# Scales of a two-layer recurrence: weight bounds from self-products on TensorE, scales computed on all partitions, the second layer's low parts cut in 256-column pieces

**Profile.** One profiled execution on the slowest core, in us unless ns is written; L12 is line 12 of the kernel. 1 busy time (PEld: TensorE's weight loads), 2 busy tenths in 40 slices (PEclk: granted clock), 3 DMA queues, 4 the chain that ended last, 5 costly groups with the idle time before them and its releaser, 6 DMA issues.

```text
span 357.2 us, 23335 instructions; the slowest of 8 cores (356.4 to 357.2 us)
## 1 busy us (share of the span) xinstructions
PE 328.8 (92%) x10002; PEld 308.5 (86%) x10002; DVE 263.4 (74%) x1293; ACT 248.5 (70%) x1198; POOL 116.6 (33%) x330
## 2 busy tenths in 40 slices
PE   2476857999999999999999999999999999999996
PEld 1135647999999999999999999999999999998974
DVE  1686878998897977777777777777777777667743
ACT  4665664777677777777777777777777777776742
POOL 2000312334333333333333333333333333333311
PEclk9998887999999999999999999999999999999998
DMA  7994000000000001000100000000000000001000
GB/s 183 288 333 144 2 2 3 6 32 7 4 34 6 33 5 36 4 33 6 34 5 34 6 33 5 35 5 33 6 5 33 7 34 4 34 6 34 4 34 31
DMA packets 5431, 14.11 MB, mean 39 GB/s; under 512 B 720, under 2 KB 976, under 8 KB 5328
## 3 DMA queue, kind: packets, MB, share of 16 engines
q1 hardware_dynamic: 5328, 12.62, 11.1%
HBM read 8.43 MB, written 4.19 MB: 35 GB/s over the span
## 4 chain that ended last, share of the span: by engine, by line
PE 84%; DVE 7%; ACT 4%; issue 2%; DMA 2%; SPq 0%; POOLq 0%; POOL 0%; DVEq 0%; ACTq 0%
PE acc L377 29%; PE acc L367 26%; PE acc L347 15%; PE acc L349 8%; PE acc L343 3%; DMA w_in<-wz 2%; DVE w_lo_in L754 1%; DVE z L797 1%; DVE arg L810 1%; DVE x_peak_parts L666 1%; ACT squares L501 1%; PE acc L470 1%; ACT h L574 1%; ACT gate L568 0%; DVE w_lo_rec L754 0%
## 5 line engine op out<-in xcount | busy, mean ns | idle before, releaser
L797 DVE TENSOR_REDUCE z<-acc 128x32 f32<-128x64 f32 (+1 forms) x389 | 94.6, 244 | 69.1 <-PE acc L377 48.5
L347 PE MATMUL acc<-x_parts,w_hi_in 128*128 128x128 f16 (+1 forms) x768 | 117.9, 240 | 0.0
L367 PE MATMUL acc<-h_parts,w_in 128*128 128x16 f16 x2816 | 110.3, 169 | 1.1 <-ACT h_parts L608 0.6
L377 PE MATMUL acc<-h_parts,w_in 128*128 128x32 f16 x2816 | 107.8, 176 | 0.4 <-issue 0.2
L349 PE MATMUL acc<-x_parts,w_lo_in 128*128 128x64 f16 (+1 forms) x768 | 108.1, 204 | 0.0
L948 POOL TENSOR_TENSOR x_leaked<-h,leak 128x64 f32<-128x64 f32 x127 | 42.5, 335 | 190.2 <-DVE h_parts L818 190.2
L367 PEld LDWEIGHTS acc<-h_parts,w_in 128*128 128x128 f16 x2816 | 92.9, 96 | 5.9 <-ACT h_parts L608 3.4
L377 PEld LDWEIGHTS acc<-h_parts,w_in 128*128 128x128 f16 x2816 | 89.8, 96 | 1.0 <-issue 0.3
L347 PEld LDWEIGHTS acc<-x_parts,w_hi_in 128*128 128x128 f16 x768 | 70.7, 98 | 2.2
L349 PEld LDWEIGHTS acc<-x_parts,w_lo_in 128*128 128x128 f16 x768 | 70.8, 98 | 0.0
L568 ACT ACTIVATE gate<-z 128x32 f32<-128x32 f32 x256 | 50.9, 201 | 28.4 <-DVE z L797 14.0
(11 more groups left out here) (102 smaller groups left out, 281.5 us busy)
## 6 DMA issues: line engine op xcount, KB each, us to landing
out<-outs SPq DMA_DIRECT2D x15, 256.0 KB, 2.3
x_in<-x SPq DMA_DIRECT2D x5, 512.0 KB, 18.7
w_rec<-wh SPq DMA_DIRECT2D x4, 512.0 KB, 11.5
x_in<-x SPq DMA_DIRECT2D x6, 256.0 KB, 9.7
w_in<-wz SPq DMA_DIRECT2D x2, 512.0 KB, 6.4
w_in<-wx SPq DMA_DIRECT2D x2, 512.0 KB, 12.4
out<-outs SPq DMA_DIRECT2D x1, 192.0 KB, 1.9
out<-outs SPq DMA_DIRECT2D x1, 64.0 KB, 1.5
```

The lines of the kernel that those rows point to most:

```text
L347: nc.tensor.matmul(acc, w_hi[layer][W_IN][:, k, cols], x_parts[:, :, :, k, :], start=False, stop=False, skip_group_check=True)
L367: mm = nc.tensor.matmul(acc[:, 0, at, :], w_rec(layer, step, 1)[:, k, g * P:(g + 1) * P], h_parts[layer][:, k, 0, :], start=first and step ...
L377: mm = nc.tensor.matmul(acc[:, :, at, :], w_rec(layer, step, 0)[:, k, g * P:(g + 1) * P], h_parts[layer][:, k, :, :], start=False, stop=k ...
L797: nc.vector.tensor_reduce(z[layer][:, of(ks), :], acc(chunk), AXIS.X, ALU.add).then_inc(z_made[layer], 1)
```

**Starting point.**

| what | value |
|---|---|
| time, median of 3 runs | 359.38 us |
| the profiled execution, its own time | 358.94 us |
| its span on the slowest core | 357.2 us |
| PE (TensorE) busy | 328.8 us, 92% |
| DVE (VectorE) busy | 263.4 us, 74% |
| ACT (ScalarE) busy | 248.5 us, 70% |
| chain that ended last | PE 84%, DVE 7%, ACT 4%, issue 2%, DMA 2% |

**Computes.**

```python
def layer0(x, h, W, b, alpha):          # Wh = W[:, :512], Wz = W[:, 512:]
    gate = sigmoid(h @ Wh.T + x_t @ Wz.T + b)
    h = tanh(h * (1 - alpha) + gate * x_t)
x = x + layer0(x, cond, W, b, alpha)
def layer1(x, h, Wx, Wh, b):
    h = tanh(x_t @ Wx + b + h @ Wh)
x = x + layer1(x, cond, Wx, Wh, b)
```

**Patch.** The bound of a weight matrix is now the trace of the sum of its blocks' products with themselves: 16 products of 128x128 blocks (the upper halves of the float32 words, read as bfloat16 with a stride) add up in PSUM, VectorE sums the diagonal through a mask, and a product with a constant matrix puts the mean on every partition. The exponent arithmetic is then done on all partitions, so nothing is spread back. The initial state is bounded by its peak and both layers' first states are made at the start. The second layer's self-products run in slots 0 and 1. Its low parts are cut in 16 pieces of 256 columns in slots 1 to 7, where 8 pieces of 512 were cut in slots 4 to 7; its high parts are rounded from slot 1 on, where it was slot 3. The filling products of TensorE are counted anew.

```diff
-W_PARTS, W_PIECES = 2, 4
+ROWS = 7
+ROOT_FROM = 201
+PEAK_FROM = 134 + BIAS
+GUARDS = (2.0 ** (2 * (ROOT_FROM - BIAS - MOST) - BIAS), 2.0 ** (PEAK_FROM - BIAS - MOST - BIAS))
+BOTH = 2 * BIAS
+W_PARTS, W_PIECES, CUT_PIECES = 2, 4, 8
...
-ROUNDS = (0, 0, 0, 2, 1, 2, 1, 2)
-CUTS = ((0, 0), (0, 0), (0, 0), (0, 0), (1, 1), (1, 1), (1, 1), (1, 1))
+ROUNDS = (0, 1, 2, 1, 1, 1, 1, 1)
+CUTS = ((0, 0), (0, 1), (1, 1), (1, 1), (1, 1), (1, 1), (1, 2), (2, 2))
...
-FILL = (0, 0, 3, 3, 0, 0, 3)
+FILL = (0, 0, 2, 3, 0, 0, 3)
...
-            def keep_warm(count):
+            def keep_warm(count, out=warm_out):
                 for n in range(count):
-                    mm = nc.tensor.matmul(warm_out, zeros[:, :P], zeros[:, :], start=True, stop=True)
+                    mm = nc.tensor.matmul(out, zeros[:, :P], zeros[:, :], start=True, stop=True)
                 mm.then_inc(warmed, 1)
-            def turn_squares(group):
-                pe.wait_ge(square_made[group], 1)
-                for n in range(GROUP_SIZE[group]):
-                    mm = nc.tensor.transpose(top_row[group][:, n], square_sum[group][:, n:n + 1], ident[:, :])
-                mm.then_inc(squares_turned[group], 1)
-            def spread_early(group):
-                pe.wait_ge(early_step[group], 2)
-                nc.tensor.matmul(early_spread[group], ones_row[:, :], early_bits[group][:, :].bitcast(F32),
-                                 start=True, stop=True).then_inc(early_sent[group], 1)
-            def turn_x_peak(epoch):
+            def multiply_by_itself(matrix, n):
+                layer, which = divmod(matrix, 2)
+                halves = w_raw[layer][which][:, :, :].bitcast(BF16).rearrange("p k (n two) -> p k n two", two=2)
+                pe.wait_ge(w_loaded[layer][which][n], DMA_INC)
+                last = K // W_PARTS * (n + 1) - 1
+                for k in range(K // W_PARTS * n, last + 1):
+                    for g in range(K):
+                        block = halves[:, k, g * P:(g + 1) * P, 1]
+                        mm = nc.tensor.matmul(gram[matrix], block, block, start=k == g == 0, stop=k == g == K - 1)
+                if n == W_PARTS - 1:
+                    mm.then_inc(gram_done[matrix], 1)
+            def send_mean(out, guard, column):
+                width = out.shape[1]
+                nc.tensor.matmul(out, one_row_each[:, :], guards[:, guard:guard + width], start=True, stop=False)
+                return nc.tensor.matmul(out, one_row_each[:, :], column.broadcast_to([P, width]), start=False, stop=True)
+            def send_trace(matrix):
+                pe.wait_ge(trace_made[matrix], 1)
+                send_mean(mean[matrix], 0, trace[matrix][:, :]).then_inc(mean_sent[matrix], 1)
+            def send_x_peak(epoch):
                 pe.wait_ge(x_peak_made, epoch + 1)
-                nc.tensor.transpose(x_top_row, x_peak[epoch][:, :], ident[:, :]).then_inc(x_turned, 1)
-            def spread_set(layer, epoch):
-                pe.wait_ge(set_step[layer], 4 * (epoch + 1))
-                nc.tensor.matmul(spread[layer][epoch], ones_row[:, :], set_bits[layer][epoch][:, :].bitcast(F32),
-                                 start=True, stop=True).then_inc(set_sent[layer], 1)
+                send_mean(x_mean[epoch], 1, x_peak[epoch][:, :]).then_inc(x_sent, 1)
...
             pe.wait_ge(zeroed, 1)
+            keep_warm(6, acc0_bank[0][0][:, :])
             pe.wait_ge(ident_ready, 3)
             for layer in range(2):
                 turn_bias(layer)
+            pe.wait_ge(guards_set, 3)
+            pe.wait_ge(cond_peak_made, 1)
+            send_mean(cond_mean, 1, cond_peak[:, :]).then_inc(cond_sent, 1)
+            multiply_by_itself(IN0, 0)
+            keep_warm(1, acc0_bank[0][0][:, :])
+            multiply_by_itself(IN0, 1)
+            keep_warm(1, acc0_bank[0][0][:, :])
+            send_trace(IN0)
+            keep_warm(4, acc0_bank[0][0][:, :])
+            multiply_by_itself(REC0, 0)
+            keep_warm(3, acc0_bank[0][0][:, :])
+            multiply_by_itself(REC0, 1)
+            keep_warm(2, acc0_bank[0][0][:, :])
+            pe.wait_ge(cond_step, 1)
+            send_trace(REC0)
             pe.wait_ge(b_made, 2)
-            turn_squares(FIRST)
-            spread_early(FIRST)
-            keep_warm(3)
-            turn_squares(REC0)
-            keep_warm(9)
-            turn_x_peak(0)
+            keep_warm(8)
+            pe.wait_ge(root_made[IN0], 1)
+            send_x_peak(0)
             keep_warm(4)
-            spread_set(0, 0)
-            keep_warm(5)
             pe.wait_ge(scale_row_made[0], 1)
...
+                if at == 0:
+                    for n in range(W_PARTS):
+                        multiply_by_itself(IN1, n)
+                if at == 1:
+                    send_trace(IN1)
+                    for n in range(W_PARTS):
+                        multiply_by_itself(REC1, n)
+                if at == 2:
+                    send_trace(REC1)
+                    pe.wait_ge(root_made[IN1], 1)
...
-                if at == TURN1:
-                    turn_squares(SECOND)
-                if at == TURN1 + 2:
-                    spread_early(SECOND)
-                if at == TURN1 + 3:
-                    pe.wait_ge(early_made[SECOND], 1)
-                    spread_set(1, 0)
...
-            for n in range(SQUARE_PARTS):
-                sum_weight_squares(FIRST, W_IN, 0, W_IN, n)
-            act.wait_ge(small_loaded, DMA_INC)
-            for n in range(SQUARE_PARTS):
-                sum_squares(FIRST, COND, n, h_init[:, of(HALVES[n])])
-            sum_weight_squares(REC0, 0, 0, W_REC, 0)
-            act.wait_ge(early_made[FIRST], 1)
-            for n in range(2):
-                round_w(0, W_IN, n, early[FIRST][:, W_IN:W_IN + 1], W_PIECES)
-            sum_weight_squares(REC0, 0, 0, W_REC, 1)
-            for n in range(2, W_PIECES):
-                round_w(0, W_IN, n, early[FIRST][:, W_IN:W_IN + 1], W_PIECES)
-            sum_weight_squares(SECOND, W_IN, 1, W_IN, 0)
-            sum_weight_squares(SECOND, W_IN, 1, W_IN, 1)
+            act.wait_ge(w_in_scale_made[0], 1)
+            for n in range(W_PIECES):
+                if n % (W_PIECES // W_PARTS) == 0:
+                    act.wait_ge(w_loaded[0][W_IN][n * W_PARTS // W_PIECES], DMA_INC)
+                round_w(0, W_IN, n, w_in_scale[0], W_PIECES)
             act.wait_ge(scales_made[0], 1)
+            act.wait_ge(x_loaded[0], DMA_INC)
             round_first(0)
             for n in range(W_PIECES):
+                act.wait_ge(w_loaded[0][W_REC][n * W_PARTS // W_PIECES], DMA_INC)
                 round_w(0, W_REC, n, scales[0][0][:, C_REC:C_REC + 1], W_PIECES)
...
-                sum_weight_squares(SECOND, W_REC, 1, W_REC, n)
...
+            def find_field(out, src, shift):
+                return nc.vector.tensor_scalar(out, src.bitcast(I32), shift, MANTISSA, ALU.logical_shift_right,
+                                               ALU.logical_shift_left)
+            def times_plus(out, src, times, plus):
+                return nc.vector.tensor_scalar(out, src, times, plus, ALU.mult, ALU.add)
+            def take_trace(matrix):
+                dve.wait_ge(gram_done[matrix], 1)
+                dve.wait_ge(ident_ready, 3)
+                if matrix:
+                    dve.wait_ge(trace_made[matrix - 1], 1)
+                nc.vector.scalar_tensor_tensor(diagonal[:, :], gram[matrix], 1.0, ident[:, :], ALU.mult, ALU.mult,
+                                               accum_out=trace[matrix][:, :]).then_inc(trace_made[matrix], 1)
+            def take_root(matrix):
+                layer, which = divmod(matrix, 2)
+                dve.wait_ge(mean_sent[matrix], 1)
+                find_field(root_field[matrix][:, :], mean[matrix], MANTISSA + 1).then_inc(root_made[matrix], 1)
+                dve.wait_ge(root_made[matrix], 1)
+                if which == W_IN:
+                    times_plus(w_in_bits[layer][:, :], root_field[matrix][:, :], -1.0,
+                               ROOT_FROM * UNIT).then_inc(w_in_scale_made[layer], 1)
+                    times_plus(in_cap[layer][:, :], root_field[matrix][:, :], -1.0,
+                               (ROOT_FROM + PEAK_FROM) * UNIT).then_inc(caps_made[layer], 1)
+                    times_plus(set_offset[layer][:, C_X:C_X + 1], root_field[matrix][:, :], 1.0,
+                               -ROOT_FROM * UNIT).then_inc(offset_made[layer], 1)
+                else:
+                    times_plus(rec_cap[layer][:, :], root_field[matrix][:, :], 1.0,
+                               -(ROOT_FROM + TOP + BIAS) * UNIT).then_inc(caps_made[layer], 1)
+            def take_cond_peak():
+                dve.wait_ge(small_loaded, DMA_INC)
+                nc.vector.tensor_reduce(cond_peak[:, :], small_in[:, :K * B], AXIS.X, ALU.max,
+                                        apply_absolute_value=True).then_inc(cond_peak_made, 1)
+            def take_cond_scale():
```

(177 more changed lines are left out.)

125 lines of the change are left out of this document (26 added, 99 removed).

**Outcome.** Run time stayed within half a per cent, down by 0.38%.

| | time, median | ratio to the kernel before, 95% interval |
|---|---|---|
| before | 359.43 us (11 runs) | |
| changed | 358.50 us (11 runs) | 0.9962 [0.9947, 0.9976] |

The changed kernel is faster by 0.4%, about 1.4 us (0.9 to 1.9 us by the interval), where 3.1 us were forecast. The ratio is taken from runs in the faster of the chip's two states alone; the medians of the table differ by 0.9 us. The first thing to see is the list of the cores of its profiled execution (358.36 us): span, and mean granted TensorE clock.

The account below looks back on a forecast made before the run. The span was set by the opening, eight first-layer-only steps and the TensorE-bound loop of both layers, which the change hardly touches. Terms -3 + 3.3 - 3.4 = -3.1 us gave 356.3 us, range 352.8 to 359.3.

Parts of the forecast that it names:

- "-3 us" for the opening: Up to the first recurrent product: first scale about 2 us earlier, full set of scales 3 us earlier, so -3 us.
- the two other terms: Steps 0 and 1 at +3.3 us for added self-products and mean's products; steps 2 to 8 at -3.4 us.
- Steps 0 and 1, forecast +3.3 us: First two steps: second-layer self-products and the mean's products enter TensorE's order, +1.3 us and +2 us.
- forecast +1.3: Step 0: TensorE is already what the next step waits for; +1.3 us after taking off the transposes.
- forecast +2: Step 1: with input products ahead of them, self-products go beyond the recurrence's own wait, +2 us.
- The reason: Steps 0 and 1: 16 self-products per second-layer matrix cost 1.8 us, the mean's products about 0.5 us, on TensorE.
- The price of the self-products, 1.8 us for 16: Steps 0 and 1: 128 columns at 0.11 us, from filling products of 512 columns in 0.45 us; 16 cost 1.8 us.
- the forecast's way to a slower kernel: Strided self-products take twice as long and run at the lower clock; steps 0 and 1 lose 8 us: 361 us.
- Steps 2 to 8, forecast -3.4 us: Smaller, spread cuts save 0.7 us in each of four steps; denser TensorE at second layer's start saves 0.6 us.
- the cuts were forecast at 2.8 us: Steps 2 to 8: half-size pieces spread over seven steps save 0.7 us in each of four.
- the mechanism: Steps 2 to 8: a 0.82 us cut exceeds VectorE's waiting gap; half-size pieces, spread over seven steps, should mostly fit.
- The price of 0.11 us for 128 columns: TensorE cost of one self-product in steps 0 and 1, from filling products of 512 columns in 0.45 us.

**Why the prediction was wrong.**

The prediction, 356.3 us, took 3 us off the opening, added 3.3 us to steps 0 and 1 for the second layer's self-products, and took 3.4 us off steps 2 to 8 for the smaller cuts. The kernel took 358.5 us, a ratio of 0.9962 to the kernel before: a gain of 1.4 us.

**The main cause of the small gain: the opening's gain was lost again at TensorE's clock.** From one kernel's slowest core to the other's, the full set of scales came 2.1 us earlier, and so did the first input product (23.06 us for 25.19), but step 0's first sum came 0.5 us later (29.31 for 28.81). With the spreading back of the scales the filling products that ran behind it went too: TensorE idled 1.67 us ahead of its first 36 input products, where it had been 0.79 us. On seven of eight cores these products then ran wholly or partly at a granted clock of 0.5 (1.2 GHz); on the slowest core all did, in 5.50 us, where they had taken 2.86 us at 2.4 GHz. Two runs show that this is the cause. With ten filling products instead of four in that place, and nothing else, the changed kernel took 356.18 us (ratio 0.9903), and the clock was 1.00 in these products on all cores. And the kernel before, with one filling product there instead of five, so that it idled 1.65 us, went up to 362.04 us (ratio 1.0056).

The step of the prediction that failed is "-3 us" for the opening: it ended the sum at the scales, and took the products behind them at the price they had before. In the mean of the cores the first input product came 3.3 us earlier (2.3 to 2.6 us in three further kernels that do the same up to there but for filler), and step 0's first sum only 1.5 us earlier. The diff showed that five filling products were going, and the trace before had the same filler at the pace of either clock. That the run with ten filling products comes near the forecast's 356.3 us is in part luck, since the two other terms were off as well, in opposite directions.

The Trainium skill says in "TensorE: Matmul & The Clock Gate", Part 1 (The HAM clock gate), that the slow clock is the default and activity releases the throttle. The trace agrees: in the kernel before, the same filling product of 512 columns is followed by the next after 0.42 to 0.43 us early in the opening and after 0.21 us later in it.

**Why it cost the metric more than the mean.** The mean span of the eight cores fell by 2.5 us (356.75 to 354.27), the slowest core's by 0.6 us (357.2 to 356.6) in the profiled executions. Not every core lost its clock: one kept it in the opening and in the first steps, and ended at 350.9 us. The slowest core is 5.7 us behind it: 1.5 us up to the first input product, 2.7 us from there to step 0's first sum, 1.2 us from there to the second layer's first sum, and 0.3 us in all the rest. In the first of these stretches the filling products themselves are on the slowest core's chain, four in 1.87 us where the other core took 1.02 us. Over all executions the spread of the cores grew from 0.8 to 2.8 us before to 4.4 to 6.5 us, and the time is that of the last core. With the longer filler the spread was 1.9 to 3.5 us.

**Steps 0 and 1, forecast +3.3 us: measured +1.9 us, with another 0.9 us in step 2.** Step 0 grew from 4.04 to 5.14 us (forecast +1.3), step 1 from 2.33 (2.1 in the forecast, which counted along the chain) to 3.10 us (forecast +2), step 2 from 2.37 to 3.25 us. The reason was only half right. With one self-product in place of 16 for each matrix the kernel took 357.6 us, only 0.6 us less (ratio 0.9945, its interval overlaps the changed kernel's): on cores at full clock step 0 fell from 4.34 to 3.48 us, and step 1 stayed at 3.08 us. In step 1 two chains end at about the same time, the self-products and the chain of mean, root, scale, first rounding and first cut, one waiting for the other; with the rounding and the cut moved out of it and all self-products in place it took 2.85 us. In step 2 it is the roundings and pieces of the low parts that were moved there (with those back in their old slots step 2 took 2.63 us). The price of the self-products, 1.8 us for 16, was right for the low clock alone: they took 1.71 us in step 0 of the slowest core, and 0.96 us in its step 1 at the full clock (a quarter of a filling product at that clock, 16 times, is 0.84 us). So reading them with a stride did not double their time, which was the forecast's way to a slower kernel.

**Steps 2 to 8, forecast -3.4 us: measured -2.2 us, of which steps 3 to 8 gave 3.1 us and step 2 took back 0.9 us.** Steps 3 to 8 sum to 18.5 us where they had 21.6. With 512-column pieces in the old slots again, and the rest of the change in place, the kernel took 361.21 us (ratio 1.0044), 2.9 us more; the cuts were forecast at 2.8 us. The size was right, the mechanism in part. In step 5 the changed kernel cuts half as many columns, in two pieces of 0.46 and 0.48 us instead of 0.73 and 1.01 us, and takes 2.41 us instead of 3.42. In step 7 it cuts as many as before, and its four small pieces take longer than the two large ones did when they were put back (1.76 us for 1.49); the step is 0.82 us shorter because its first piece, rounded in an earlier step, no longer waits 1.17 us for ScalarE. So what gained was the spreading over seven steps, which was forecast, and the earlier rounding, which was not; no run set the two apart in the other steps. That small pieces fit better into VectorE's waits is not shown.

Not settled: why the clock fell in step 0 on five cores and stayed up on three. The five had a granted clock of 0.69 to 0.71 over that step and took 5.5 to 5.8 us, the three had 1.00 and took 4.3 us, so the time goes along with the clock; no run changed it there alone.

**What to carry to other kernels.**

When a change shortens a chain of small operations that TensorE waits for, look at what TensorE does meanwhile: filling products belong to the wait, not to the code that is removed, and they must be counted again up to the first real product. See also that the filler does not get onto the chain itself. Check the clock of that stretch on every core, since on eight cores the time is that of the one that fared worst. And when VectorE work is put between the links of a recurrence, spread it over as many links as there are, and let each piece need only what was made a step earlier.

**What the hardware showed beside that.**

The clock fell on seven of eight cores of the changed kernel around an idle time of 1.67 us (1.46 us on one core), with another of 1.34 us shortly before it (on the slowest core the last filler ahead of it ended at 18.6 us). With 0.38 us instead of 1.67 us in the same place it was up on all eight. In the kernel before, with 0.79 us, it was up on seven; on the eighth it was 0.83 over the first products, and they took 3.44 us. The core of the changed kernel that kept its clock had the same idle times as those that lost it.

The granted clock in the records is not to be trusted at the start. The kernel before shows 1.00 from 10 to 20 us, but its filling products are started 0.42 us apart there, twice the later 0.21 us; so TensorE ran at the lower level, 1.2 GHz. From its windows view and its timeline (weight loads of the filler):

```profile
10.00:20.00 10.00, 6.39 (x17) 2.21 (x17) 7.79 (x30) 6.24 (x13) 0.57 (x2) 1.00 1.00 327
```

```profile
17.19 0.15 PEld L302 LDWEIGHTS gate<-zeros 128*128 128x128 f16 x1 [0.28 <-issue]
17.61 0.15 PEld L302 LDWEIGHTS gate<-zeros 128*128 128x128 f16 x1 [0.28 <-issue]
```

The Trainium skill advises in "TensorE: Matmul & The Clock Gate", Part 1, not to trust the clock's single events fully; here the pace of equal products was the check. The price of 0.11 us for 128 columns, taken from these filling products for the prediction, was therefore already one of the lower clock.
